# Mamba-2 block with feed-forward: exp(A) moved from the old state's output onto C, exponents two chunks ahead, TensorE loops unrolled

### What does this kernel compute?

```python
Gm = jnp.einsum('bclhn,bcshn->bclsh', Cc, Bc)
M = Gm * Lmat.transpose(0, 2, 3, 4, 1)          # Lmat = exp(segsum(A_dt))
Y_diag = jnp.einsum('bclsh,bcshp->bclhp', M, X)
...
sdo = jnp.exp(A_cs).transpose(0, 2, 3, 1)       # A_cs = cumsum(A_dt) in the chunk
Y_off = jnp.einsum('bclhn,bchpn->bclhp', Cc, prev_states) * sdo[..., None]
y = (Y_diag + Y_off).reshape(b, L, H, P) + D_res
```

### What was edited?

exp(A_cs) is computed once in the prologue for all heads, stored in DRAM, and loaded per chunk, broadcast over the partitions, into `cdec` (512 KB). VectorE multiplies it by C there, and the old state's product with it is accumulated into the diagonal products' PSUM bank. The matmul EB, its exp and two VectorE operations on `y_off` go. The exponents D have two buffers in PSUM, and are made two chunks ahead; their exp stays in PSUM, where VectorE reads it. The state product is split into two column halves, as is the new output product. TensorE's two loops are unrolled in the program. VectorE's decay products move ahead of the addition into `hsc`.

```diff
+        ecs_dram = nc.dram_tensor("ecs_scratch", (G, 2, NC, 2, UP, P), F32, kind="Internal").ap()
...
+                sp.wait_ge(s_ecs, 1)
+                for J in range(G):
+                    for r in range(2):
+                        for q in range(2):
+                            h = 16 * J + 8 * r + 4 * q
+                            sp.dma_start(ecs_dram[J, q, :, r, :, :].rearrange("c i t -> i c t"), ecs[h:h + UP, :, :])\
+                              .then_inc(s_ecst, 16)
...
-                with pe.Fori(3, G) as g:
+                for g in range(3, G):
                     group(g)
...
-        D, EB, YD, YO, ST = banks(2, 2), banks(6), banks(7), banks(0), banks(1)
+        D, ST, YD = [banks(2, 2), banks(0, 2)], banks(6), banks(7)
...
+                def load_ecs(J, q, c):
+
+                    wait(sp, s_yd, done8(J, q, c - 1))
+                    sp.dma_start(cdec[c % 2][:, :, :].rearrange("p r n -> p (r n)"),
+                                 ecs_dram[J, q, c].partition_broadcast(P)).then_inc(s_ecs[c % 2], 16)
...
                     for c in range(NC - 2):
                         load_bcg(J, q, c + 2)
+                        load_ecs(J, q, c + 2)
...
+                    abs_sums(J, q, 1)
+                    exp_sums(J, q, 1)
                     for c in range(NC):
-                        if c + 1 < NC:
-                            abs_sums(J, q, c + 1)
-                            exp_sums(J, q, c + 1)
+                        if c + 2 < NC:
+                            abs_sums(J, q, c + 2)
+                            exp_sums(J, q, c + 2)
...
+                def decayed_c(J, q, c):
+
+                    loads = 4 * (2 * J + q) + c // 2 + 1 if c % 2 else 3 * (2 * J + q) + c // 2
+                    dve.wait_ge(s_ecs[c % 2], 16 * loads)
+                    dve.wait_ge(s_bcg[c % 2], 16 * (8 * J + 4 * q + c // 2 + 1))
+                    v = cdec[c % 2][:, :, :].rearrange("p r (i l) -> p r i l", i=UP)
+                    dve.tensor_tensor(v, v, bcg[c % 2][:, :, 1, :].unsqueeze(1).to_broadcast([P, 2, UP, P]),
+                                      ALU.mult).then_inc(s_cd, 1)
...
                     for c in range(NC):
                         y = hsc[:, 4 * q:4 * q + UP, tok(c)]
-                        if c:
-                            dve.wait_ge(s_yo, done7(J, q, c))
-                            dve.wait_ge(s_eexp, done7(J, q, c))
-                            wait(dve, s_y2, done7(J, q, c - 1))
-                            dve.tensor_tensor(y_off[:, :], YO, edec[c % 2][:, :], ALU.mult).then_inc(s_t1, 1)
+                        if c + 1 < NC:
+                            decayed_c(J, q, c + 1)
                         if c < NC - 1:
                             dve.wait_ge(s_s, done7(J, q, c + 1))
...
                             ins.then_inc(s_state, 1)
+                        if c + 1 < NC:
+                            decay_products(J, q, c + 1)
                         dve.wait_ge(s_yd, done8(J, q, c) + 1)
                         dve.tensor_tensor(y, y, YD.rearrange("p (i l) -> p i l", i=UP), ALU.add)\
                            .then_inc(s_y1, 1)
-                        if c + 1 < NC:
-                            decay_products(J, q, c + 1)
-                        if c:
-                            dve.wait_ge(s_y1, done8(J, q, c) + 1)
-                            dve.wait_ge(s_t1, done7(J, q, c))
-                            dve.tensor_tensor(y, y, y_off[:, :].rearrange("p (i l) -> p i l", i=UP), ALU.add)\
-                               .then_inc(s_y2, 1)
...
                 def sum_decays(J, q, c):
 
                     for r in range(2):
-                        last = pe.matmul(banks(2 + r), sums_st[:, r, tok(c)], sums_mv[:, :, tok(c)],
-                                         start=True, stop=True)
+                        out = D[c % 2][:, r * BANK:(r + 1) * BANK]
+                        for h in range(2):
+                            t0 = c * P + h * HD
+                            last = pe.matmul(out[h * HD:(h + 1) * HD, :], sums_st[:, r, t0:t0 + HD],
+                                             sums_mv[:, :, tok(c)], start=True, stop=True)
                     last.then_inc(s_d, 1)
-
-                def sum_starts(J, q, c):
-
-                    wait(pe, s_eexp, done7(J, q, c - 1))
-                    pe.matmul(EB, half_st[:, :], sums_mv[:, :, tok(c)], start=True, stop=True).then_inc(s_e, 1)
...
                         if c:
                             pe.wait_ge(s_state, done7(J, q, c))
-                            wait(pe, s_t1, done7(J, q, c - 1))
-                            for i in range(UP):
-                                last = pe.matmul(YO[:, tok(i)], state[s][:, tok(i)], b[:, i, 1, :],
-                                                 start=True, stop=True)
-                            last.then_inc(s_yo, 1)
-                        else:
-                            pe.wait_ge(s_tev, tile4(J, q, UP))
                         if c < NC - 1:
                             pe.wait_ge(s_xdec, done7(J, q, c + 1))
                             for i in range(UP):
-                                last = pe.matmul(ST[:, tok(i)], b[:, i, 0, :], xdec[s][:, tok(i)],
-                                                 start=True, stop=True)
+                                for r in range(2):
+                                    n0 = r * HD
+                                    last = pe.matmul(ST[n0:n0 + HD, tok(i)], b[:, i, 0, n0:n0 + HD],
+                                                     xdec[s][:, tok(i)], start=True, stop=True)
                             last.then_inc(s_s, 1)
-                        if c + 1 < NC:
-                            pe.wait_ge(s_dexp, done8(J, q, c) + 1)
-                            sum_decays(J, q, c + 1)
-                            sum_starts(J, q, c + 1)
                         pe.wait_ge(s_m, done8(J, q, c) + 1)
                         if c:
                             pe.wait_ge(s_y1, done8(J, q, c))
+                            pe.wait_ge(s_cd, done7(J, q, c))
                         for i in range(UP):
                             for r in range(2):
                                 x0 = i * P + r * HD
                                 last = pe.matmul(YD[r * HD:(r + 1) * HD, tok(i)], hst[:, c, x0:x0 + HD],
-                                                 m_t[s][:, r, tok(i)], start=True, stop=True)
+                                                 m_t[s][:, r, tok(i)], start=True, stop=(c == 0))
+                            if c:
+                                for r in range(2):
+                                    x0 = i * P + r * HD
+                                    last = pe.matmul(YD[r * HD:(r + 1) * HD, tok(i)], state[s][:, x0:x0 + HD],
+                                                     cdec[s][:, r, tok(i)], start=False, stop=True)
                         last.then_inc(s_yd, 1)
+                        if c + 2 < NC:
+                            sum_decays(J, q, c + 2)
                         if c in FOLLOW:
                             gate_half(J, q, FOLLOW[c])
...
-                with pe.Fori(1, G) as J:
+                for J in range(1, G):
                     norm_group(J, False)
```

More of the change, by code:

```diff
@@ L45 @@
 KN = KR + 3 * UP
-KS = KN + 3 * UP
+KS = P
 def wait(eng, sem, value):
@@ L113, in build @@
         sums_st = sb("sums_st", [KS, 2, L], BF16)
-        half_st = sb("half_st", [KS, P], BF16)
-        rows_f = sb("rows_f", [KS, 8], F32)
+        rows_f = sb("rows_f", [KS, 6], F32)
         cpar = sb("cpar", [P, 2 * UP, TAPS + 2], F32)
@@ L294, in prologue @@
     xT_hi, xT_lo, acc, ident, tri, ones = (a[n] for n in ("xT_hi", "xT_lo", "acc", "ident", "tri", "ones"))
-    dts_dram, lnd_dram, w_main = a["dts_dram"], a["lnd_dram"], a["w_main"]
+    dts_dram, lnd_dram, ecs_dram, w_main = a["dts_dram"], a["lnd_dram"], a["ecs_dram"], a["w_main"]
     w_hi, w_lo, w_raw, hb, mv, rstd, eps_t, x_sb, stats = (
         a[n] for n in ("w_hi", "w_lo", "w_raw", "hb", "mv", "rstd", "eps_t", "rows_sb", "stats"))
-    sums_mv, sums_st, half_st, rows_f = (a[n] for n in ("sums_mv", "sums_st", "half_st", "rows_f"))
+    sums_mv, sums_st, rows_f = (a[n] for n in ("sums_mv", "sums_st", "rows_f"))
     ctx = ExitStack()
@@ L324, in prologue @@
         rest = sb("prest", [HEADS, L], F32)
+        ecs = sb("pecs", [HEADS, NC, P], F32)
         most = sb("pmost", [HEADS, 1], F32)
@@ L348, in prologue @@
         s_scaled, s_lnd, s_lrest, s_lst = sem("scaled"), sem("lnd"), sem("lrest"), sem("lst")
+        s_ecs, s_ecst = sem("ecs"), sem("ecst")
         s_part, s_parta, s_keep = sem("part"), sem("parta"), sem("keep")
@@ L431, in _ @@
                 sp.wait_ge(s_lst, 16 * 3)
+                sp.wait_ge(s_ecst, 16 * 4 * G)
                 sp.wait_ge(s_lnb, 1)
@@ L443, in _ @@
                     .then_inc(s_pat, 1)
-                pool.tensor_copy(half_st[:, :].rearrange("k (r d) -> k r d", r=2),
```

(61 more changed lines are left out.)

### What did one profiled run look like?

The page is one execution under the profiler, slowest core; times in us unless marked ns, Lnnn a source line. Parts: engine busy times, 40 slices in busy tenths (PEclk is TensorE's granted clock), DMA queues, the critical chain, the costliest instruction groups (busy, mean ns, idle before and its releaser), DMA issues. The chain is left out here.

```text
span 2015.6 us, 30945 instructions
## 1 busy us (share of the span) xinstructions
PE 1926.9 (96%) x10946; PEld 1536.2 (76%) x10946; DVE 1398.4 (69%) x1646; ACT 1144.5 (57%) x1461; POOL 511.1 (25%) x374
## 2 busy tenths in 40 slices
PE   6899999999999999999999999999999999978997
PEld 5687777777777777777777777777777777756886
DVE  7776687668766876678677857785778567874236
ACT  4545576557645764576467646764676467632133
POOL 1341250125013501351135113510351034200001
PEclk9999999999999999999999999999999999989999
DMA  2364333333223333333333333333323332411122
GB/s 91 111 186 143 118 117 94 99 110 124 96 96 112 121 99 97 111 111 106 101 111 107 110 101 110 108 105 101 115 101 112 101 115 89 160 58 37 48 67 90
DMA packets 102631, 211.11 MB, mean 105 GB/s; under 512 B 14768, under 2 KB 41008, under 8 KB 102512
## 3 DMA queue, kind: packets, MB, share of 16 engines
q1 hardware_dynamic: 100128, 205.37, 32.5%
q0 software_dynamic: 2384, 3.94, 0.6%
HBM read 191.97 MB, written 17.30 MB: 104 GB/s over the span
## 5 line engine op out<-in xcount | busy, mean ns | idle before, releaser
L60 PE MATMUL psum<-xT_hi,w_hi 128*128 128x512 f32 x1336 | 543.2, 407 | 25.1 <-DVE w_lo L1035 9.2
L61 PE MATMUL psum<-xT_lo,w_hi 128*128 128x512 f32 x1336 | 523.6, 392 | 0.0
L62 PE MATMUL psum<-xT_hi,w_lo 128*128 128x512 f32 x1336 | 523.0, 391 | 0.0
L1340 POOL TENSOR_TENSOR hsc<-hb,cpar 128x1024 f32<-128x1024 f32 x64 | 137.2, 2144 | 902.7 <-ACT hb L1128 902.7
L1223 DVE SCALAR_TENSOR_TENSOR hb<-psum,cpar,hb 128x1023 f32<-128x1023 f32 x189 | 242.3, 1282 | 142.6 <-ACT hb L1109 138.1
L60 PEld LDWEIGHTS psum<-xT_hi,w_hi 128*128 128x128 f32 x1336 | 251.6, 188 | 107.1 <-issue 35.1
L62 PEld LDWEIGHTS psum<-xT_hi,w_lo 128*128 128x128 f32 x1336 | 251.7, 188 | 55.5
L61 PEld LDWEIGHTS psum<-xT_lo,w_hi 128*128 128x128 f32 x1336 | 252.0, 189 | 46.6
L1194 DVE TENSOR_TENSOR m_t<-m_t,bcg 128x1024 f32<-128x1024 f32 x128 | 183.9, 1437 | 85.5 <-ACT m_t L1063 85.5
L68 PE MATMUL psum<-w_hi,g_hi 128*128 128x512 f32 x512 | 206.0, 402 | 3.7 <-DVE g_lo L1275 3.2
L69 PE MATMUL psum<-w_lo,g_hi 128*128 128x512 f32 x512 | 202.9, 396 | 0.0
(11 more groups left out here) (154 smaller groups left out, 3055.6 us busy)
## 6 DMA issues: line engine op xcount, KB each, us to landing
bcg<-bcg_scratch SPq DMA_DIRECT2D x128, 768.0 KB, 4.4
w_raw<-w_main SPq DMA_DIRECT2D x256, 256.0 KB, 2.6
w_raw<-w_ffn SPq DMA_DIRECT2D x22, 256.0 KB, 2.6
w_raw<-w_down SPq DMA_DIRECT2D x22, 256.0 KB, 2.6
w_raw<-w_bcdt SPq DMA_DIRECT2D x17, 256.0 KB, 2.8
bcg_scratch<-hb SPq DMA_DIRECT2D x8, 512.0 KB, 3.2
bcg_scratch<-pb_st SPq DMA_DIRECT2D x8, 512.0 KB, 3.3
bcg_scratch<-pg_st SPq DMA_DIRECT2D x8, 512.0 KB, 4.6
```

The costliest lines, as they stand in the source:

```text
L60: pe.matmul(out, w_hi[:, w], x_hi[:, kc, cols], start=(kc == 0), stop=False)
L61: pe.matmul(out, w_hi[:, w], x_lo[:, kc, cols], start=False, stop=False)
L62: last = pe.matmul(out, w_lo[:, w], x_hi[:, kc, cols], start=False, stop=(kc == KC - 1))
L1340: pool.tensor_tensor(hsc[:, 4 * q + i, :], hb[i % 2][:, :], cpar[:, 4 * q + i, TAPS + 1:TAPS + 2].to_broadcast([P, L]), ALU.mult).then_inc ...
```

### How fast was the old version?

| | before |
|---|---|
| median of 3 runs | 2016.21 us (2015.91 to 2018.51) |
| profiled execution | 2017.4 us, span 2015.6 us |
| TensorE busy | 1926.9 us, 96% |
| VectorE busy | 1398.4 us, 69% |
| ScalarE busy | 1144.5 us, 57% |
| GpSimd busy | 511.1 us, 25% |
| DMA, hardware queue | 205.37 MB, 32.5% of 16 engines' span |
| granted TensorE clock, mean | 0.993 |

### What happened to the run time?

New time over old: 1.0182, so slower.

The changed kernel takes 2053.48 us (median of 4 runs, 2050.18 to 2056.74) against 2016.29 us: 1.0182 times as long, 95% interval 1.0163 to 1.0201, 37.2 us slower.

A forecast was written before the change was run, and what follows sets the result against it. TensorE was taken to bound the kernel, busy 1926.9 of 2015.6 us. The sum was 2016 - 26 saved work + 75 stall, about 2065 us, range 2018 to 2105; chance of slower 0.78.

The forecast's parts named there:

- TensorE's saved work: TensorE in the scan: dropped broadcast matmul less the cost of splitting two products, net about 26 us saved.
- the dropped matmul: TensorE's matmul broadcasting exp's argument: 0.31 us from its start to the next step, 112 times, 35 us saved.
- splitting two products: TensorE's two 128-wide products as pairs of 64 columns: about 0.08 us a chunk more, 9 us back.
- The place and the kind of the wait: Head of VectorE's round: exp(A)*C awaits its late load, delaying state, decay products and bank-freeing addition; 2.4 to 2.8 us, 32 times.
- the loads' landing: The 512 KB exp(A) load behind the 768 KB load: 1.3 to 1.7 us beyond 4.3, so 5.6 to 6.0 us.
- the wait at the bank: TensorE's output bank, into chunks 3 and 5: free about 10 us after the load's issue, wanted after 7.4 us.
- The size of the wait: TensorE's stall: 77 to 90 us at 32 places without a gate half, some 10 us into chunk 7; 75 us carried.
- a discount: Stall on TensorE: some of the 77 to 90 us and some 10 us taken as hidden, leaving 75 us.
- VectorE's chain from the product to the freed bank: VectorE's four operations after the load lands: 1.43 + 0.68 + 1.43 + 0.68 = 4.2 us.
- TensorE's own steps from the end of chunk 1 to its use of the bank: TensorE where no gate half follows: one gate half 2.9, a chunk 3.5 and the state product 1.0 us, 7.4 us.
- The way to the other side: Loads land so early that VectorE never holds TensorE; only saved work counts, about 1990 us; chance of faster 0.17.

### Why was the prediction right?

**The main cause.** The kernel became 37.2 us slower (2053.5 against 2016.3 us; forecast 2065, range 2018 to 2105) because VectorE's product exp(A)*C stands first in each chunk's round and waits for loads that are issued only when the chunk before is done. In order behind it stand the state, the decay products and the addition that frees the output bank, and TensorE needs all three. VectorE waited 148.2 us for the broadcast exp(A) (512 KB, 5.2 us from issue to landing, issued 0.5 us behind a 768 KB load); TensorE's idle time before the state and diagonal products rose from nothing to 62.3 us. With a third buffer that let exp(A) be loaded one chunk earlier, the kernel took 2015.0 us. With C loaded one chunk earlier as well, it took 1988.7 us, with TensorE's instructions, VectorE's order and nearly all bytes (260.4 of 264.6 MB) as in the change. So issuing both loads a chunk earlier gives back 2053.5 - 1988.7 = 64.8 us.

**The account, by parts of the profiled executions.** Up to the first state product the change takes 210.6 us against 202.6, 8.0 us more. In the eight groups, 1541.2 us before, unrolling TensorE's loops alone gave 1534.2 us (-7.0). With both loads early the groups took 1497.9 us, another 36.3 us less: TensorE is busy 46.6 us less in them (1517.9 to 1471.3) and idle 10.3 us more. In the change, with the loads late, they took 1567.6 us (+69.7). With 0.2 us in the rest this is +34.6 us, the difference of the two profiled executions; the steps add up by their making, so the sum is no further proof. The 69.7 us shrink to 64.8 in the whole time mainly because the kernel with early loads reaches its first state product later still, at 214.9 us.

**TensorE's saved work: the sum near, its parts not.** The prediction took 26 us, from 0.31 us for the dropped matmul less 0.08 us a chunk for splitting two products. TensorE's busy time fell 24.8 us, but this is luck. Splitting did not cost where it could be read: in a chunk without a wait the old state's output and the diagonal products together take 1.75 us, against 0.89 + 1.02 us before. In the groups TensorE's busy time fell 30.5 us in the change, and 47.9 us (1519.2 to 1471.3) with the loads early. Before the scan it grew by 5.5 us (170.3 to 175.8), for which the prediction had no term, and that part took 8.0 us longer. What lengthens it stays open.

**The place and the kind of the wait: right.** The prediction said that the product at the head of VectorE's round would hold back the addition that frees the output bank, and that the loads' landing decides it. It estimated the landing at 5.6 to 6.0 us after the chunk's end; 0.5 + 5.2 = 5.7 us came out. It counted the wait at the bank alone; the state product, which comes first on TensorE, has 24.4 of the 62.3 us ahead of it.

**The size of the wait: right in total, partly by luck.** The prediction expected 2.4 to 2.8 us at each of the 32 places where no gate half follows, 77 to 90 us, and some 10 us into the last chunk, and carried 75 us after a discount. The idle time is 1.4 us at each of these places, 43.8 us, and 6.5 us into the last chunk; another 12.0 us lie where a gate half does follow, for which it had no term. Two terms of the 2.4 us were mis-sized. VectorE's chain from the product to the freed bank took 3.56 us (1052.36 to 1055.92 us, into chunk 3 of one unit), not 4.2; a decay product took 1.22 us there, not 1.43. And TensorE's own steps from the end of chunk 1 to its use of the bank took 7.86 us (1046.81 to 1056.02, less 1.35 us of idle time), not 7.4.

**Unrolling: left out.** The prediction gave it no term. It was worth 7.4 us in the kernel before (2018.4 to 2011.0 us) and 17.2 us in the changed one (2070.7 us with the loops rolled again). Without it the change would have been 54 us slower.

**The way to the other side** was that the loads would land early enough, with about 1990 us. With both loads issued a chunk earlier the kernel took 1988.7 us. The mechanism is the one named; that the figures meet is partly luck, since 1990 has neither the unrolling nor the longer start in it.

The Trainium skill, in "DMA: Bandwidth & Descriptors", Rules for kernel authors, says to issue a DMA early and to wait on its semaphore late. The runs agree: issuing both loads a chunk earlier gave back 64.8 us and waiting later, with the product moved behind the addition, 21.7 us, although DMA engines were busy only 38.6% of the span.

### What carries over to other kernels?

When an operation gets a new input from DRAM, count from the event that frees its buffer to the landing, and compare that with when the engine in front reaches the operation; if it is later, the whole round behind it is late by the difference, even if each engine has less to do. Put such an operation behind what other engines wait for, or load one buffer further ahead. Here the order alone brought 2053.5 us down to 2031.8 and a further buffer for one input to 2015.0, about the 2016.3 us of before; only further buffers for both inputs brought a clear gain, 1988.7 us. The stretch ahead of the changed loop belongs in the sum as well: here it took 8.0 us longer. And an idle time that the profile puts down to "issue" is checked against the ends of the other engines' operations: here it was VectorE's state, done 0.10 us before in all 35 cases.

### What was not expected of the hardware?

A turn of TensorE's rolled loop over the groups cost 1.05 us of idle time (6.3 us in 6 turns), which is absent with the loops unrolled. The Trainium skill, in "Advanced Engine Details and Errata", Control Flow Timing, gives about 108 ns for a compare-and-branch; the turn measured here is about ten times that, so the turn's price here is not such a branch alone.

In the changed kernel, where TensorE runs into waits, rolled loops cost 17.2 us, in the kernel before 7.4 us. In the changed kernel the idle time before the state product was 38.6 us with them and 24.4 us without. What in the rolled program makes the waits longer was not isolated and stays open.
